# One branch of a graph-attention kernel moved from behind the epilogue to a place between the aggregation and the epilogue

## The chip, the cores and the metric

The kernel runs on all 8 NeuronCores of one Trainium2 chip. Each core computes 512 of the 4096 output rows, and no core talks to another. The time of a run is the device time of the slowest core in microseconds (us). A core has five engines, each with its own instruction stream: TensorE (PE for its products, PEld for its weight loads), VectorE (DVE), ScalarE (ACT), GpSimd (POOL) and SyncE (SP). They wait for each other through semaphores.

## The reference, cut to what matters

```python
h = relu(layernorm(x))                          # 4096 x 128
# the layer, for each row i of h:
logx = logmap0(h); Wx = logx[:, 1:] @ W_gcn
h_in = logmap0(proj(expmap0([0, Wx])))          # the same direction, its length clipped
h    = h_in @ W_att
e    = h @ a_att[:F] + (h @ a_att[F:]).T
att  = softmax(where(adj > 0, e, -9e15), axis=1)
emb  = proj(elu(att @ h))
out  = x + expmap0(sigmoid(logmap0(emb)))
```

The softmax over a row's neighbours j needs only the part of e that depends on j, since the other part is the same for the whole row.

## The kernel before, in words

**Front.** VectorE normalises the 32 tiles of 128 rows of x, TensorE transposes them and multiplies them by 23 probe columns of W_gcn, ScalarE squares and takes logarithms for the lengths. From these come a score per node and its weight.

**Aggregation.** In eight chunks of four tiles ScalarE scales and rounds the features (`scale`, `round_high`), VectorE turns the adjacency into masks (`masks`) and takes the low parts (`low`), and TensorE multiplies both parts by the masks (`neighbours`, L928, 64 products 128x512). Ahead of the last four of these products stand 32 small products that sum over all nodes (`sum_of_all`, L934; the semaphore `mean_made`). The last product raises `summed`.

**Guard.** The fast way assumes that no length was clipped and that no score is too far from the maximum. `bounds` (L618 to L620) and `guard` (L625 to L628) on VectorE test this after the last `low`: bounds on the squared length of each node, the sum of the 23 squared probes (`n2`), a flag per node (`bad`), and its maximum (`any_bad`, semaphore `bad_ready`). ScalarE makes the squared probes in two instructions (L370) after its last rounding.

**Epilogue.** `epilogue` on VectorE, `finish` on ScalarE and `outputs` on TensorE do the rest: the column sum `mcol` (L761) and its product (L966), the aggregate copied out of PSUM (L376), two halves of output products (L972, L977), ELU, a length, tanh, an exponential map and the store of `res` by SyncE.

**The branch.** After `outputs(0)` TensorE sums `any_bad` over the partitions (L983), VectorE makes the integer `flag` of it (L812), and each of the five engines loads the flag into a register (L985, L834, L404, L267, L231) and skips its general path unless the flag is set (L986, L835, L405, L268, L233). The general path does the aggregation again with a true row maximum and then the whole epilogue a second time (`turn` 1). With these inputs the flag is 0, so every engine jumps over its general path.

What sets the order of the work is the order in which the program is written: each engine runs its stream from top to bottom, and waits are written by hand. A general path stands in the stream where it is written, ahead of what follows it.

Of the kernel before, what the change touches and what calls it, by code (L numbers as in the profile page):

```python
# [20 lines left out]
P = 128  # L21
# [60 lines left out]
def layer(nc, x, adj, weights, out):  # L82
# [3 lines left out]
    with ctx:  # L86
# [102 lines left out]
        gen_args, gen_weights = sem("gen_args"), sem("gen_weights")  # L189

# [23 lines left out]
        def _(sp):  # L214
# [7 lines left out]
            def store(turn):  # L222

                for half in range(2):
                    sp.wait_ge(res_ready, 2 * turn + half + 1)
                    rows = res[:, half * HALF:(half + 1) * HALF, :].rearrange("p t f -> p (t f)")
                    sp.dma_start(out[:, half * HALF * F:(half + 1) * HALF * F], rows).then_inc(stored, 16)

            store(0)
            sp.wait_ge(flag_ready, 1)  # L230
            general = sp.value_load(flag[0:1, 0:1])  # L231
            sp.wait_ge(stored, 32)
            with sp.If(general > 0):  # L233
                store(1)
                sp.wait_ge(stored, 64)

        @block.gpsimd
        def _(pool):
# [21 lines left out]
            def inverse_roots(turn):  # L260

                pool.wait_ge(s2_ready, turn + 1)
                pool.tensor_tensor(einv[:, :], s2[:, :], minus_half[:, :], ALU.pow).then_inc(einv_ready, 1)  # L263

            inverse_roots(0)
            pool.wait_ge(flag_ready, 1)
            general = pool.value_load(flag[0:1, 0:1])  # L267
            with pool.If(general > 0):  # L268
                inverse_roots(1)

        @block.scalar
        def _(act):
# [33 lines left out]
            def logarithms(b):  # L306
                act.wait_ge(zz_ready, b + 1)
                step(act.activation(lw[:, batch(b)], zz[:, batch(b)], ACT.Ln, bias=1.0))
                act.activation(ew[:, batch(b)], lw[:, batch(b)], ACT.Exp, scale=-1.0).then_inc(lw_ready, 1)

# [48 lines left out]
            round_high(2)  # L359
            weights_of(1)  # L360
# [7 lines left out]
            for half in range(2):  # L368
                act.wait_ge(probed, (half + 1) * GROUPS // 2)
                act.activation(probe_sq[:, half * TILES // 2:(half + 1) * TILES // 2, :],  # L370
                               pProbe[half][:, :, 0:PROBES], ACT.Square).then_inc(probe_squared, 1)

            def finish(turn):
                act.wait_ge(summed, turn + 1)
# [3 lines left out]
                for half in range(2):  # L378
                    tiles = slice(half * HALF, (half + 1) * HALF)
                    act.wait_ge(m_ready, 2 * turn + half + 1)  # L380
                    act.activation(m[:, tiles, :], m[:, tiles, :], ACT.Exp).then_inc(ex_ready, 1)  # L381

                act.wait_ge(e_ready, 2 * turn + 2)
# [3 lines left out]
                act.wait_ge(length_ready, turn + 1)  # L387
                step(act.activation(root[:, :], X[:, 0:2 * OWN], ACT.Ln))
                act.activation(root[:, :], root[:, :], ACT.Exp, scale=0.5).then_inc(eroot_ready, 1)
                act.wait_ge(ez_ready, turn + 1)  # L390
                act.activation(elw[:, :], ez[:, :], ACT.Ln).then_inc(elw_ready, 1)
                act.preload_act_table_set("exp_and_others")  # L392
                act.wait_ge(ef_ready, turn + 1)
# [4 lines left out]
                act.wait_ge(n_ready, turn + 1)  # L398
# [3 lines left out]
            finish(0)  # L402
            act.wait_ge(flag_ready, 1)
            general = act.value_load(flag[0:1, 0:1])  # L404
            with act.If(general > 0):  # L405
                act.wait_ge(gen_args, 1)
                act.activation(logit, logit, ACT.Exp).then_inc(gen_weights, 1)
                act.preload_act_table_set("natural_log_exp_and_others")
                finish(1)

        @block.vector
        def _(dve):
            step, col_step = Chain(dve, dve_step), Chain(dve, column_step)
# [200 lines left out]
            def bounds():  # L614


                for b in range(2):
                    dve.tensor_scalar(pb[:, batch(b)], sq[:, length(b)], need[:, 0:1], None, ALU.mult)  # L618
                step(dve.tensor_scalar(far[:, :], dd[:, :], negD[:, 0:1], None, ALU.add))
                step(dve.tensor_tensor(far[:, :], far[:, :], far[:, :], ALU.mult))  # L620
# [420 lines left out]
```

## Time and profile before

| what | value |
| --- | --- |
| median of 3 runs | 63.69 us (63.63 to 64.26) |
| the profiled execution | 63.81 us, core spans 61.2 to 61.9 us |
| core shown (the slowest) | core 7, span 61.9 us |
| busy: PE / PEld / DVE / ACT / POOL | 41.2 / 29.9 / 48.2 / 37.9 / 7.6 us |
| last product of the aggregation to the end of the span | some 16.6 us of 61.9 |

The span runs from the first to the last instruction of a core. The time of the execution is 1.9 us longer than the longest span. DVE is the busiest engine, but the stretches differ: up to some 45 us all three compute engines are nearly full, behind that they wait for each other in turn.

### The profile page before, as it was taken

How to read it: one execution, taken by the hardware profiler on the slowest of the kernel's cores; microseconds unless marked ns; L12 is line 12 of the kernel's file. 1: busy time of each engine (PE TensorE's matmuls, PEld its weight loads, DVE VectorE, ACT ScalarE, POOL GpSimd, SP SyncE). 2: the span in 40 equal slices, each digit the busy share in tenths (PEclk: the TensorE clock that was granted, in tenths of full speed). 3: DMA queues.
4: the chain of work that ended last, by engine and by line, in shares of the span. 5: the costliest groups of instructions: out<-in, count | busy, mean ns of one | idle time of the engine just before them, and what ended most of it. 6: DMA issues, size and time to landing. Idle time of an engine off the chain costs nothing.

```text
span 61.9 us, 1034 instructions; the slowest of 8 cores (61.2 to 61.9 us)
## 1 busy us (share of the span) xinstructions
PE 41.2 (66%) x248; PEld 29.9 (48%) x248; DVE 48.2 (78%) x262; ACT 37.9 (61%) x143; POOL 7.6 (12%) x21
## 2 busy tenths in 40 slices
PE   0003949799999959999999999999999400000000
PEld 0003939699999959962344555444738300000000
DVE  0067399999989999999989999999965788492900
ACT  2506509398199986998959999997040345941000
POOL 5000099900000000300000300000000000016000
PEclk9999999999999999999999999999999855555555
DMA  0799999999999999999999940000000000000050
GB/s 0 185 143 282 267 344 262 208 161 159 156 180 164 161 159 169 164 164 180 172 175 161 167 77 0 0 0 0 11 0 0 0 0 0 0 0 0 11 167 19
DMA packets 2888, 6.92 MB, mean 112 GB/s; under 512 B 320, under 2 KB 832, under 8 KB 2880
## 3 DMA queue, kind: packets, MB, share of 16 engines
q0 software_dynamic: 1152, 4.19, 42.4%
q1 hardware_dynamic: 1584, 2.49, 15.1%
q10 hardware_dynamic: 144, 0.13, 0.6%
q8 instruction: 4, 0.07, 0.5%
q14 instruction: 4, 0.03, 0.3%
HBM read 10.75 MB, written 0.26 MB: 178 GB/s over the span
## 4 chain that ended last, share of the span: by engine, by line
DVE 45%; ACT 25%; PE 9%; DMA 7%; issue 4%; POOL 2%; SPq 1%; DVEq 0%; ACTq 0%
ACT sb_full L323 11%; DVE sb_stats L421 8%; DVE sb_z L425 7%; DMA sb_w_all<-weights 7%; ACT sb_arena L329 5%; PE bank L972 2%; PE bank L977 2%; ACT L392 2%; DVE sb_junk L805 2%; DVE sb_arena L611 2%; POOL sb_einv L263 2%; ACT sb_zT L292 2%; PE bank L885 2%; DVE sb_n L625 2%; PE bank L890 1%
## 5 line engine op out<-in xcount | busy, mean ns | idle before, releaser
L928 PE MATMUL bank<-sb_arena 128*128 128x512 bf16 x64 | 17.4, 424 | 0.0
L282 ACT ACTIVATE sb_arena<-sb_z 128x127 f32<-128x127 f32 x30 | 8.9, 298 | 5.2 <-DVE sb_z L425 5.2
L900 PEld LDWEIGHTS bank<-sb_probe,sb_zT 128*128 128x128 f32 x48 | 11.1, 333 | 0.0
L900 PE MATMUL bank<-sb_probe,sb_zT 128*128 128x24 f32 x48 | 10.5, 367 | 0.0
L421 DVE BATCH_NORM_STATS2 sb_stats<-sb_xs 128x6 f32<-128x128 f32 x32 | 7.6, 284 | 3.6 <-DMA sb_xs<-x 3.6
L323 ACT ACTIVATE sb_full<-sb_z,sb_gs 128x127 f32<-128x127 f32 x32 | 10.2, 389 | 0.2 <-DVE sb_gs L586 0.2
L928 PEld LDWEIGHTS bank<-sb_arena 128*128 128x128 f16 x64 | 6.2, 105 | 7.7 <-issue 1.9
L611 DVE TENSOR_SCALAR sb_arena<-sb_raw,sb_pw 128x512 bf16<-128x512 bf16 x32 | 9.6, 348 | 0.0
L885 PE MATMUL bank<-sb_idf,sb_z 128*128 128x128 f32 x32 | 8.8, 429 | 1.2 <-DVE sb_z L425 1.2
L425 DVE TENSOR_SCALAR sb_z<-sb_xs,sb_nmean 128x128 f32<-128x128 f32 x32 | 7.7, 286 | 0.1
L885 PEld LDWEIGHTS bank<-sb_idf,sb_z 128*128 128x128 f32 x32 | 6.8, 244 | 1.6 <-DVE sb_z L425 1.1
L602 DVE TENSOR_TENSOR sb_arena<-sb_full,sb_arena 128x508 f16<-128x508 f32 x8 | 5.5, 685 | 0.4
L282 ACT ACTIVATION_READ_ACCUMULATOR sb_arena<-sb_z 128x1 f32 x30 | 5.7, 190 | 0.0
L247 POOL DMA_DIRECT2D sb_raw<-adj x8 | 4.5, 597 | 6.3 <-DMA sb_xs<-x 6.3
L329 ACT ACTIVATE sb_arena<-sb_full 128x508 f16<-128x508 f32 x8 | 5.0, 622 | 0.2
L292 ACT ACTIVATE sb_zT<-bank 128x512 f32<-128x512 f32 (+1 forms) x8 | 4.6, 590 | 0.7 <-PE bank L885 0.7
L909 PE MATMUL bank<-sb_w_all 128*128 128x1 f32 x2 | 0.6, 349 | 5.6 <-DMA sb_w_all<-weights 5.6
L263 POOL TENSOR_TENSOR sb_einv<-sb_s,sb_minus_half 128x4 f32<-128x4 f32 x1 | 1.1, 1144 | 20.9 <-DVE sb_s L808 20.9
L909 PEld LDWEIGHTS bank<-sb_w_all 128*128 128x128 f32 x2 | 0.5, 314 | 5.6 <-issue 5.6
L257 POOL CAST sb_iqp<-sb_iq 128x16 f16<-128x16 f32 x2 | 0.6, 282 | 21.1 <-DVE sb_iq L594 21.1
L934 PEld LDWEIGHTS bank<-sb_iqp,sb_arena 128*128 128x128 f16 x64 | 2.4, 97 | 1.4 <-issue 0.5
L381 ACT ACTIVATE sb_m<-sb_m 128x256 f32<-128x256 f32 x2 | 0.8, 418 | 3.0 <-DVE sb_m L777 3.0
(133 smaller groups left out, 57.9 us busy)
## 6 DMA issues: line engine op xcount, KB each, us to landing
sb_raw<-adj POOLq DMA_DIRECT2D x8, 512.0 KB, 16.9
sb_xs<-x SPq DMA_DIRECT2D x7, 256.0 KB, 6.4
sb_w_all<-weights SPq DMA_DIRECT2D x1, 257.0 KB, 4.3
out<-sb_res SPq DMA_DIRECT2D x2, 128.0 KB, 2.3
sb_xs<-x ACTq DMA_DIRECT2D x1, 128.0 KB, 3.0
sb_xs<-x SPq DMA_DIRECT2D x1, 128.0 KB, 2.8
```

The lines of the kernel that those rows point to most:

```text
L247: pool.dma_start(raw[:, n * AT:(n + 1) * AT, :].rearrange("p t i -> p (t i)"), adj[n]).then_inc(adj_in[n], 16)
L282: last = act.activation(zsq[:, t, 1:F], z[:, t, 1:F], ACT.Square, accum_out=s[:, t:t + 1])
L292: act.activation(kept[:, g % 2, :], pZT[g % 2][:, :], ACT.Copy).then_inc(zT_ready, 1)
L323: last = act.activation(full[:, n % BUFFERS, k, 1:F], z[:, t, 1:F], ACT.Copy, scale=gs[:, t:t + 1])
L329: act.activation(ghi[:, n * CT:(n + 1) * CT, 1:F], full[:, n % BUFFERS, :, 1:F], ACT.Copy).then_inc(hi_ready, 1)
L421: return dve.bn_stats(stats[:, t, :], xs[:, t, :])
L425: dve.tensor_scalar(z[:, t, :], xs[:, t, :], nmean[:, t:t + 1], 0.0, ALU.add, ALU.max).then_inc(z_ready, 1)
L602: dve.tensor_tensor(glo[:, tiles, 1:F], full[:, n % BUFFERS, :, 1:F], ghi[:, tiles, 1:F], ALU.subtract).then_inc(lo_ready, 1)
L611: dve.tensor_scalar(mask[:, t, :], raw[:, t, :], 0.0, pw2[:, t:t + 1], ALU.is_gt, ALU.mult).then_inc(masks_ready, 1)
L885: last = pe.transpose(pZT[g % 2][:, t * P:(t + 1) * P], z[:, g * GT + t, :], idf[:, :])
L900: last = pe.matmul(pProbe[t // (TILES // 2)][:, t % (TILES // 2), :], zT[:, g % 2, k * P:(k + 1) * P], probe[:, :], start=True, stop=True)
L928: return pe.matmul(pAgg[:, :], features, edges, start=start and t == 0, stop=stop and t == TILES - 1)
```

## The change

- The guard is decided between the aggregation and a single epilogue. The general path of TensorE, ScalarE and VectorE now stands ahead of `outputs`, `finish` and `epilogue`, behind the branch on the flag, and no longer contains an epilogue of its own. SyncE and GpSimd have no branch any more.
- The two scalings and the distance test of `bounds` move from VectorE to GpSimd (five instructions, with the comparison that was part of L627), behind the second rounding of `iqp`.
- ScalarE squares the first half of the probes ahead of `weights_of(1)`, VectorE sums that half ahead of the masks of chunk 4, and the second half after the last `low`.
- The product of `any_bad` goes on TensorE between the 32 small products and the last four products of the aggregation. VectorE writes the flag right behind the guard and loads it before the epilogue.

In the diff the old general path and epilogue, which are the same lines with `turn` in them, are left out.

```diff
 @block.sync
-            store(0)
-            sp.wait_ge(flag_ready, 1)
-            general = sp.value_load(flag[0:1, 0:1])
+            for half in range(2):
+                sp.wait_ge(res_ready, half + 1)
...
             sp.wait_ge(stored, 32)
-            with sp.If(general > 0):
-                store(1)
-                sp.wait_ge(stored, 64)
 @block.gpsimd
+            pool.wait_ge(need_ready, 1)
+            pool.wait_ge(sq_ready, 2)
+            pool.wait_ge(d_ready, 2)
+            for b in range(2):
+                pool.tensor_scalar(pb[:, batch(b)], sq[:, length(b)], need[:, 0:1], None, ALU.mult)
+            step(pool.tensor_scalar(far[:, :], dd[:, :], negD[:, 0:1], None, ALU.add))
+            step(pool.tensor_tensor(far[:, :], far[:, :], far[:, :], ALU.mult))
+            pool.tensor_scalar(far[:, :], far[:, :], SPREAD ** 2, None, ALU.is_gt).then_inc(bounds_ready, 1)
+            pool.wait_ge(s2_ready, 1)
+            pool.tensor_tensor(einv[:, :], s2[:, :], minus_half[:, :], ALU.pow).then_inc(einv_ready, 1)
 @block.scalar
             round_high(2)
+            probe_squares(0)
             weights_of(1)
...
+            probe_squares(1)
+            act.wait_ge(flag_ready, 1)
+            general = act.value_load(flag[0:1, 0:1])
+            with act.If(general > 0):
+                act.wait_ge(gen_args, 1)
+                act.activation(logit, logit, ACT.Exp).then_inc(gen_weights, 1)
+                act.wait_ge(gen_summed, 1)
...
+            finish()
 @block.vector
             def guard():
                 dve.wait_ge(probe_squared, 2)
-                step(dve.tensor_reduce(n2[:, :], probe_sq[:, :, :], AX.X, ALU.add))
+                step(dve.tensor_reduce(n2[:, TILES // 2:TILES], probe_sq[:, TILES // 2:TILES, :], AX.X, ALU.add))
+                dve.wait_ge(bounds_ready, 1)
                 step(dve.tensor_tensor(bad[:, :], pb[:, :], n2[:, :], ALU.is_gt))
-                step(dve.scalar_tensor_tensor(bad[:, :], far[:, :], SPREAD ** 2, bad[:, :], ALU.is_gt, ALU.max))
+                step(dve.tensor_tensor(bad[:, :], far[:, :], bad[:, :], ALU.max))
                 dve.tensor_reduce(any_bad[:, :], bad[:, :], AX.X, ALU.max).then_inc(bad_ready, 1)
+                dve.wait_ge(bad_made, 1)
+                dve.tensor_scalar(flag[:, :], pFlag, 0.0, None, ALU.is_gt).then_inc(flag_ready, 1)
...
+            dve.wait_ge(probe_squared, 1)
+            dve.tensor_reduce(n2[:, 0:TILES // 2], probe_sq[:, 0:TILES // 2, :], AX.X, ALU.add)
             for n in range(SPLIT, CHUNKS):
...
-            bounds()
             guard()
+            dve.wait_ge(flag_ready, 1)
+            general = dve.value_load(flag[0:1, 0:1])
+            with dve.If(general > 0):
...
-                if turn == 0:
-                    dve.wait_ge(bad_made, 1)
-                    dve.tensor_scalar(flag[:, :], pFlag, 0.0, None, ALU.is_gt).then_inc(flag_ready, 1)
 @block.tensor
                     last.then_inc(mean_made, 1)
+                    pe.wait_ge(bad_ready, 1)
+                    pe.matmul(pFlag, ones[:, :], any_bad[:, :], start=True, stop=True).then_inc(bad_made, 1)
                 for t in range(n * CT, (n + 1) * CT):
                     last = neighbours(t, glo[:, t, :], mask[:, t, :], False, True)
             last.then_inc(summed, 1)
...
-            outputs(0)
-            pe.wait_ge(bad_ready, 1)
-            pe.matmul(pFlag, ones[:, :], any_bad[:, :], start=True, stop=True).then_inc(bad_made, 1)
             pe.wait_ge(flag_ready, 1)
             general = pe.value_load(flag[0:1, 0:1])
             with pe.If(general > 0):
...
-                outputs(1)
+            outputs()
```

On TensorE, behind the last high parts of chunk 7, the stream before reads as follows (`sb_W` and `sb_aggS` are the operands of the output products, `sb_any_bad` that of the flag's sum).

```order
L934 MATMUL bank<-sb_iqp,sb_arena 128x2 [waits q_stored,lo_ready]
L934 MATMUL bank<-sb_iqp,sb_arena 128x2 x31
L928 MATMUL bank<-sb_arena 128x512 x4
L966 MATMUL bank<-sb_W,sb_mcol 1x128 [waits mcol_ready]
L972 MATMUL bank<-sb_W,sb_aggS 128x128 [waits agg_ready]
...
L977 MATMUL bank<-sb_mW,sb_nrow 128x128
L983 MATMUL bank<-sb_any_bad,sb_ones 128x1 [waits bad_ready]
L985 TENSOR_LOAD sb_flag [waits flag_ready]
L986 COMPARE_AND_BRANCH
L992 MATMUL bank<-sb_idf,sb_z 128x128 [waits res_ready]
```

In the change the same place reads as follows.

```order
L922 MATMUL bank<-sb_iqp,sb_arena 128x2 x31
L949 MATMUL bank<-sb_any_bad,sb_ones 128x1 [waits bad_ready]
L916 MATMUL bank<-sb_arena 128x512 x4
L955 TENSOR_LOAD sb_flag [waits flag_ready]
L956 COMPARE_AND_BRANCH
L961 MATMUL bank<-sb_idf,sb_z 128x128 x4
...
L976 MATMUL bank<-sb_halves,sb_z 128x2 x31
L916 MATMUL bank<-sb_arena,sb_z 128x512 x32
L956 UNCONDITIONAL_BRANCH
L984 MATMUL bank<-sb_W,sb_mcol 1x128 [waits mcol_ready]
L990 MATMUL bank<-sb_W,sb_aggS 128x128 [waits agg_ready]
```

The sum of `any_bad` now stands ahead of the last four products, and the flag's load, the branch and the whole general path stand between those and the first output product.

On VectorE, from the last `low` of the aggregation on, the stream before reads:

```order
L602 TENSOR_TENSOR sb_arena<-sb_full,sb_arena 128x4x127 [waits hi_ready]
L618 TENSOR_SCALAR sb_pb<-sb_sq,sb_need 128x16 x2
L619 TENSOR_SCALAR sb_far<-sb_dd,sb_negD 128x32
L620 TENSOR_TENSOR sb_far<-sb_far 128x32 [waits dve_step]
L625 TENSOR_REDUCE sb_n<-sb_probe_sq 128x32 [waits probe_squared,dve_step]
L626 TENSOR_TENSOR sb_bad<-sb_pb,sb_n 128x32 [waits dve_step]
L627 SCALAR_TENSOR_TENSOR sb_bad<-sb_far,sb_bad 128x32 [waits dve_step]
L628 TENSOR_REDUCE sb_any_bad<-sb_bad 128x1 [waits dve_step]
L761 TENSOR_REDUCE sb_mcol<-bank 128x1 [waits mean_made]
```

In the change:

```order
L598 TENSOR_TENSOR sb_arena<-sb_full,sb_arena 128x4x127 [waits hi_ready]
L613 TENSOR_REDUCE sb_n<-sb_probe_sq 128x16 [waits probe_squared]
L615 TENSOR_TENSOR sb_bad<-sb_pb,sb_n 128x32 [waits bounds_ready,dve_step]
L616 TENSOR_TENSOR sb_bad<-sb_far,sb_bad 128x32 [waits dve_step]
L617 TENSOR_REDUCE sb_any_bad<-sb_bad 128x1 [waits dve_step]
L619 TENSOR_SCALAR sb_flag<-bank 128x1 [waits bad_made]
L744 TENSOR_LOAD sb_flag [waits flag_ready]
L745 COMPARE_AND_BRANCH
L750 COPY sb_zT<-bank 128x512 [waits gen_zT_made,summed]
```

The four instructions on `sb_pb` and `sb_far` are gone from here, the sum over the probes is half as wide, and the flag is made, loaded and branched on ahead of the column sum.

## Rows read from the trace of the kernel before

**Rows 1.** The cores: span from first to last instruction, mean granted TensorE clock.

```profile
core 7: 61.9 us, clock 0.896
```

**Rows 2.** The chain that ended last, 42 to 46 us: start us, us, what.

```profile
42.32 0.69 DVE sb_arena L602
...
43.70 0.93 DVE sb_n L625
...
44.65 0.20 DVE sb_bad L626
...
45.10 0.19 DVE sb_any_bad L628
45.29 0.08 DVE sb_mcol L761
...
45.41 0.38 PE bank L966 x2
...
45.80 0.71 PE bank L972 x4
```

**Rows 3.** Timeline of PE, 43 to 49 us: start us, us, engine, line, instruction, count.

```profile
43.49 0.94 PE L934 MATMUL bank<-sb_iqp,sb_arena 128*128 128x2 f16 x32
44.30 1.02 PE L928 MATMUL bank<-sb_arena 128*128 128x512 bf16 x4
...
47.72 0.71 PE L977 MATMUL bank<-sb_mW,sb_nrow 1*128 1x128 f32 x4
```

**Rows 4.** Instructions of line L986: TensorE's branch in cores 4, 5 and 7, ns min/median/max.

```profile
L986 PEldq COMPARE_BRANCH  x1: 3333/3333/3333, 56.2 to 56.2; - x1
L986 PEldq COMPARE_BRANCH  x1: 3880/3880/3880, 55.9 to 55.9; - x1
L986 PEldq COMPARE_BRANCH  x1: 3581/3581/3581, 56.5 to 56.5; - x1
```

**Rows 5.** The same view of lines L835 and L233: the branches of VectorE and SyncE.

```profile
L835 DVEq COMPARE_BRANCH  x1: 72/72/72, 58.3 to 58.3; - x1
L233 SPq COMPARE_BRANCH  x1: 45/45/45, 61.5 to 61.5; - x1
```

**Rows 6.** The DMA view of 57 to 59.3 us, then 43 to 46 us: queue, packets, MB.

```profile
q8 instruction: 1, 0.02, 2.9%
...
q8 instruction: 1, 0.02, 2.6%
```

**Rows 7.** Instructions of lines L885 (32 transposes) and L972 (4 f32 products).

```profile
L885 PE MATMUL bank<-sb_idf,sb_z x32: 417/421/472, 6.1 to 26.9; 128*128 128x128 f32 x32
L972 PE MATMUL bank<-sb_W,sb_aggS x8: 275/275/377, 45.8 to 47.5; 128*128 128x128 f32 x8
```

**Rows 8.** Line L985: TensorE's load of the flag.

```profile
L985 PEldq TENSOR_LOAD <-sb_flag x1: 487/487/487, 55.9 to 55.9; - x1
```

**Rows 9.** Timeline of ACT at 31.86 us and of POOL at 55.55 us.

```profile
31.86 0.31 ACT L313 ACTIVATE sb_pp<-sb_dd,sb_negD 128x16 f32<-128x16 f32 x1 [0.63 <-DVE sb_dd L441]
...
55.55 1.14 POOL L263 TENSOR_TENSOR sb_einv<-sb_s,sb_minus_half 128x4 f32<-128x4 f32 x1 [20.93 <-DVE sb_s L808]
```

**Rows 10.** Timeline of DVE, 35.5 to 37 us.

```profile
35.55 1.14 DVE L611 TENSOR_SCALAR sb_arena<-sb_raw,sb_pw 128x512 bf16<-128x512 bf16 x4
36.83 0.69 DVE L602 TENSOR_TENSOR sb_arena<-sb_full,sb_arena 128x508 f16<-128x508 f32 x1
```

**Rows 11.** Windows of cores 7 and 1: stretch, PE/PEld/DVE/ACT/POOL busy (count), PEclk, DMA.

```profile
48.80:49.20 0.40, 0.00 (x0) 0.00 (x0) 0.37 (x2) 0.00 (x0) 0.00 (x0) 0.86 0.00 0
49.20:53.00 3.80, 0.00 (x0) 0.00 (x0) 3.24 (x21) 2.09 (x7) 0.00 (x0) 0.50 0.00 0
...
47.70:48.40 0.70, 0.63 (x4) 0.47 (x2) 0.49 (x2) 0.31 (x1) 0.00 (x0) 0.59 0.00 0
```

**Rows 12.** Instructions of line L983 in core 1 (load, product), then in core 7 (product).

```profile
L983 PEld LDWEIGHTS bank<-sb_any_bad,sb_ones x2: 259/298/338, 47.8 to 47.9; 128*128 128x128 f32 x2
L983 PE MATMUL bank<-sb_any_bad,sb_ones x2: 344/348/352, 47.8 to 48.0; 128*128 128x1 f32 x2
...
L983 PE MATMUL bank<-sb_any_bad,sb_ones x2: 250/260/271, 48.4 to 48.5; 128*128 128x1 f32 x2
```

More of the change, by code:

```diff
@@ L220, in _ @@
                 sp.dma_start(xs[:, group(g), :].rearrange("p t f -> p (t f)"), x[g]).then_inc(x_in[g], 16)
[L222 to L227, printed above, removed]
-            store(0)
-            sp.wait_ge(flag_ready, 1)
-            general = sp.value_load(flag[0:1, 0:1])
+            for half in range(2):
+                sp.wait_ge(res_ready, half + 1)
+                rows = res[:, half * HALF:(half + 1) * HALF, :].rearrange("p t f -> p (t f)")
+                sp.dma_start(out[:, half * HALF * F:(half + 1) * HALF * F], rows).then_inc(stored, 16)
             sp.wait_ge(stored, 32)
-            with sp.If(general > 0):
-                store(1)
-                sp.wait_ge(stored, 64)
         @block.gpsimd
@@ L366, in _, with finish @@
                     keep_zT(GROUPS - 1)
[L368 to L374, printed above, removed]
+            probe_squares(1)
[5 more added lines that the diff above has]
+                act.wait_ge(gen_summed, 1)
+            def finish():
+                act.wait_ge(summed, 1)
                 for half in range(2):
@@ L771, in epilogue @@
                     tiles = slice(half * HALF, (half + 1) * HALF)
-                    dve.wait_ge(out_made, 2 * turn + half + 1)
+                    dve.wait_ge(out_made, half + 1)
                     step(dve.reciprocal(rden[:, tiles], pOut[half][:, :, 0]))
@@ L876, in _ @@
+            epilogue()
         @block.tensor
@@ L1007, in _, with outputs @@
                     last = pe.matmul(pMean, z[:, t, :], halves[:, :], start=(t == 0), stop=(t == TILES - 1))
-                last.then_inc(mean_made, 1)
+                last.then_inc(gen_mean_made, 1)
                 for t in range(TILES):
                     last = neighbours(t, z[:, t, :], logit[:, t, :], True, True)
-                last.then_inc(summed, 1)
-                outputs(1)
+                last.then_inc(gen_summed, 1)
+            def outputs():
+                pe.wait_ge(mcol_ready, 1)
+                pe.matmul(pMW, mcol[:, :], W2[:, :], start=True, stop=True).then_inc(mW_made, 1)
+                for half in range(2):
+                    pe.wait_ge(agg_ready, half + 1)
+                    for t in range(HALF):
+                        own = slice((half * HALF + t) * P, (half * HALF + t + 1) * P)
+                        pe.matmul(pOut[half][:, t, :], aggS[:, own], W2[:, :], start=(t == 0), stop=False)
+                    pe.wait_ge(nrow_ready, half + 1)
+                    pe.wait_ge(mW_ready, 1)
+                    for t in range(HALF):
+                        own = slice((half * HALF + t) * P, (half * HALF + t + 1) * P)
+                        last = pe.matmul(pOut[half][:, t, :], nrow[:, own], mW[:, :], start=False,
+                                         stop=(t == HALF - 1))
+                    last.then_inc(out_made, 1)
+            outputs()
 def kernel(**inputs):
```

167 lines of the change are left out of this document (66 added, 101 removed).

## The prediction

> **What bounds the kernel now.** I read the cores first, then the chain that ended last, the timeline of TensorE (PE), the instructions of the branch lines one by one, and the granted clock by stretches. The slowest core is core 7, span 61.9 us [rows 1]; its execution took 63.81 us, 0.12 above the median of 63.69, so the sum is made against 63.81 and then lowered by 0.12. In the chain the reader is to see that the last `low` ends at 43.01 (42.32 + 0.69), that guard and column sum follow on VectorE up to 45.37, and that the output products begin at 45.41 [rows 2]. This looks as if the guard held the path. The timeline of PE says otherwise: from 43.49 PE does the 32 small products and from 44.30 the last four products of the aggregation, which end at 45.32 [rows 3]. The first output product on the aggregate (L972, 45.80) needs that sum anyway. So the guard on VectorE costs the path at most 0.1 us now. From 45.41 to 48.43 the output products are the path (the last group begins at 47.72 and takes 0.71 [rows 3]), and behind them the epilogue.
>
> **The branch.** Now it costs nothing, since it stands at the end of each stream. But its rows show what it takes. On VectorE it is 72 ns, on SyncE 45 ns [rows 5]. On TensorE it is 3.33, 3.88 and 3.58 us in cores 4, 5 and 7 [rows 4]; those two are the shortest and the longest of the eight cores. In core 7 it lasts from 56.5 to 60.0, and one packet of an instruction queue (q8, 0.02 MB) moves in that time; a packet of the same queue moves at 43 to 46 us, while PE runs straight on without a gap [rows 6]. I read this so: instructions are fetched in pieces, ahead of an engine that runs straight on; a jump over more than has been fetched waits for a piece.
>
> How far does TensorE jump? A transpose leaves one product record, with one weight load (32 for 32), an f32 product two of each (8 for 4) [rows 7]. The general path before has 36 transposes and 106 products: 36x2 + 106x4 = 496 records. Without the nine output products there are 97: 72 + 388 = 460. That is 7% less, and the jump begins some 40 records earlier in the stream. A piece of 0.02 MB is small beside such a jump, so I expect the fetch to remain, with its duration of core 7, 3.58 us, bounds 3.33 and 3.88 [rows 4].
>
> The Trainium skill speaks on both sides here. "Runtime: NRT & Kernel Launch", section "Instruction fetch mechanics", says that a taken branch out of the window of two pages forces a fetch, and that TensorE's memory holds 2048 instructions; by the rule the wait stays, by the 2048 it would not be there, and the sum would be that of the first rival. "Advanced Engine Details and Errata", section "Control Flow Timing", gives about 108 ns for a compare-and-branch, which leads to the same rival. The rows of TensorE [rows 4] agree with neither of these two figures.
>
> **Part by part, on core 7.**
> - *Guard on VectorE.* The sum over half the probes is bounded by half and the whole of 0.93 [rows 2]; I take 0.55, a little over half, since a part is fixed. It can begin at about 42.93, where the instruction behind `low` begins now. Three steps follow; from 44.65 to 45.29 they take 0.64 [rows 2]. `bad_ready` comes at 42.93 + 0.55 + 0.02 + 0.64 = 44.14, before PE is through with the small products at 44.28. So PE does not wait for it; with the upper bound it would wait 0.2.
> - *Sum of the flag on PE.* 0.25 in core 7 for the second of its two f32 passes [rows 12], some 0.2 to 0.38 in all ahead of the last four products: `summed` moves from 45.32 to about 45.53. By itself this would be paid; it hides under the branch below. The sum is out at 44.66, VectorE writes the flag (about 0.18 with its start) at 44.84.
> - *Load and branch.* PE loads the flag in 0.49 [rows 8]: 44.87 to 45.36. It branches at 45.42, and with 3.58 [rows 4] the first output product starts at 49.06, where it started at 45.41 [rows 2]. L972 waited 0.07 of its 0.38 behind it [rows 2] for the copy of the aggregate, a wait that falls away, since ScalarE has copied by then. **Term: +3.6** (3.3 to 3.95). The same loads and branches on VectorE and ScalarE last under 0.7 and lie under it, as do the column sum and the copies. All output products are queued behind the branch, and `finish` and `epilogue` wait for them.
> - *TensorE's clock.* In core 7 the granted clock is 0.86 of full speed on the mean of 48.8 to 49.2 and 0.5 (1.2 of 2.4 GHz) behind that, and in core 1 it falls between 47.7 and 48.4, both right after their output products [rows 11]. In the change PE stands idle from 45.5 to 49.06 instead, so I expect the fall ahead of the output products or in their course. At the low level the load of core 1 takes 338 ns where the first, still partly at the high one, takes 259, and its product 352 where core 7 has 250 [rows 12]: a factor of 1.4. Of the 3.02 us of output products that makes +1.2; at twice the time for the pass work alone (18 passes of some 0.107) it would be +1.9, with the gaps doubled too some +2.4. Zero if the clock holds until they are through. I take **+1.5**, as the slowest of eight cores will be one that fell early, bounds 0 to 2.4.
> - *ScalarE.* The squares of the first half go into a stretch in which ScalarE sits idle for 0.63 us [rows 9]; they take about 0.4 and cost nothing. The cover is thin, but what stands behind it waits for VectorE.
> - *VectorE ahead of chunk 4.* The added half sum occupies some 0.45. The masks from 35.55 are issued by 36.6, and the next `low` starts at 36.83 [rows 10], so 0.2 is hidden at once; the rest is made up over the following chunks, where `low` waits again for ScalarE's rounding.
> - *GpSimd.* Five short instructions; even at 1.14 each [rows 9] they are done by 41 us, long before 43.5. If they were late, the guard would be, and PE ahead of its last four products.
> - *Tails.* SyncE no longer branches behind the stores: 0.045 [rows 5] and the way to it. **Term: -0.1** (0 to -0.2). The end of the other engines' branches lies under the stores.
>
> Sum: 63.81 + 3.6 + 1.5 - 0.1 = 68.8, against the median 68.7. **Forecast 68.7 us**, 8% slower.
>
> **Rivals.**
> - *The jump finds its target.* If the shorter jump ends in what has been fetched, TensorE's branch takes 0.05 to 0.07 as on the other engines [rows 5]. The output products then begin when VectorE has loaded the flag, branched and summed the column, about 45.7 instead of 45.41, and 0.25 remains behind that: 63.69 + 0.25 - 0.1 = 63.8, no change. For it: 460 records instead of 496, and the four other engines. Against: eight cores out of eight wait over 3.3 us now, and 460 records are still most of that distance. It decides at the length at which the target lies within the fetched pieces. 8%. For faster by over 1% something else must fall away too, such as the 0.1 of the guard and a luckier tail; the rows show no more than some 0.3 of it. 2% of the chance.
> - *The target is fetched, but the piece ends within the output products.* Then a part of them runs at 45.6, and the rest waits for the next piece, which is asked for at the jump, so until about 49. Of the 3.0 us of output products 1 to 2.5 are then done: 3.6 - (1 to 2.5) leaves +1.1 to +2.6, 64.8 to 66.3 with a high clock, up to 67 with a low one. For it: the target shifts by some 80 records. 8%.
> - *The fetch waits for another one.* A packet moves at 43 to 46 us as well [rows 6]. If the jump has to wait until that piece is done, up to 1.2 us are added: 69.9, and over 70.4 with the whole loss of the clock. 4%.
>
> **Numbers.** The forecast's own case has 78%: from 63.69 + 3.3 + 0 - 0.2 = 66.8 to 63.69 + 3.95 + 2.4 = 70.0, and a little more where PE waits for the guard. The range of 66.4 to 70.4 takes in this case, a part of the second rival and most of the third, and leaves out the first, some 15 in 100. A measurement of this kernel tells a change from none at about 1%, 0.64 us. Slower by over 1%: 78 + 8 + 4 and a remainder of 1, 0.91. Within 1%: 0.07. Faster: 0.02.
>
> **What would show it.** In the changed profile: TensorE's branch lasts over 3.3 us and begins near 45.4; a packet of the instruction queue moves in it; the first output product starts at about 49; the chain of waits passes through PE's branch; granted clock 0.5 during output products that take 4 to 5.4 us instead of 3.0; the guard is through by 44.2 and the last `low` ends at about 43.0 as before. Wrong if the branch takes under 0.2 (then 63.8), if the clock stays at 1.0 through the products (67.2), or if the last `low` comes later than 43.3, which would mean that the moved squares or the half sum are not hidden.

## The result, and the profile after

The changed kernel takes **68.94 us** (median of 5, 68.61 to 69.24) against 63.69: ratio 1.079, 95% interval 1.075 to 1.083. The forecast was 68.7. The total was met, but two terms of the sum were not: the clock cost more than was put down for it, and the tail gave back more.

First the cores of the changed kernel (span, mean granted clock), the shortest and the slowest, and from its page the granted clock in 40 slices of the span:

```profile
core 2: 65.4 us, clock 0.873
core 5: 66.8 us, clock 0.854
...
PEclk9999999999999999999999999999655555555555
```

The slowest core is 4.9 us longer than the 61.9 of [rows 1]; the executions themselves took 68.61 and 63.81, 4.8 apart. Next, the timeline of core 5 from the last `low` to the output products, and the last work of VectorE (start us, us, engine, line, instruction, in brackets the idle time ahead of it and what ended it):

```profile
42.29 0.69 DVE L598 TENSOR_TENSOR sb_arena<-sb_full,sb_arena 128x508 f16<-128x508 f32 x1
42.90 0.53 DVE L613 TENSOR_REDUCE sb_n<-sb_probe_sq 128x16 f32<-128x368 f32 x1
...
43.91 0.19 DVE L617 TENSOR_REDUCE sb_any_bad<-sb_bad 128x1 f32<-128x32 f32 x1
...
44.16 0.38 PE L949 MATMUL bank<-sb_any_bad,sb_ones 128*128 128x1 f32 x2
...
44.40 1.02 PE L916 MATMUL bank<-sb_arena 128*128 128x512 bf16 x4
44.58 0.16 DVE L619 TENSOR_SCALAR sb_flag<-bank 128x1 int32<-128x1 f32 x1 [0.47 <-PE bank L949]
...
48.93 0.59 PE L984 MATMUL bank<-sb_W,sb_mcol 128*1 128x128 f32 x2 [3.51 <-issue]
...
49.45 1.23 PE L990 MATMUL bank<-sb_W,sb_aggS 128*128 128x128 f32 x4
...
52.91 1.22 PE L995 MATMUL bank<-sb_mW,sb_nrow 1*128 1x128 f32 x4
...
63.52 1.13 DVE L857 SCALAR_TENSOR_TENSOR sb_res<-sb_sg,sb_esh,sb_xs 128x127 f32<-128x127 f32 x4
```

The last `low` begins at 42.29, as before [rows 2]; all that was moved ahead of it is hidden. The guard is through at 44.10, the flag is written at 44.74, and the aggregation ends at 45.42. Then TensorE stands idle for 3.51 us, for which the view names no releaser ("issue"). What it does there shows in the instructions of the flag's load and of the branch (lines L955 and L956, ns min/median/max):

```profile
L955 PEldq TENSOR_LOAD <-sb_flag x1: 486/486/486, 44.8 to 44.8; - x1
...
L956 PEldq COMPARE_BRANCH  x1: 3554/3554/3554, 45.3 to 45.3; - x1
```

The DMA view of core 5 from 45.3 to 48.9 shows one packet in that time, in the thirteenth of 40 slices, so at 46.4 us, 1.1 behind the start of the branch; TensorE goes on 2.5 us after that:

```profile
DMA  0000000000007000000000000000000000000000
...
q8 instruction: 1, 0.02, 1.8%
```

The output products themselves are slower: 1.22 us a group, where [rows 3] have 0.71. Windows of core 5 (stretch, length, busy time and count of PE, PEld, DVE, ACT, POOL, then PEclk, DMA share, GB/s) give the reason, the clock at its low level of 1.2 GHz from the first product on:

```profile
45.30:48.90 3.60, 0.12 (x1) 0.00 (x0) 0.16 (x1) 0.66 (x2) 0.00 (x0) 0.78 0.02 5
48.90:54.10 5.20, 5.17 (x18) 3.79 (x18) 1.57 (x6) 0.42 (x1) 0.00 (x0) 0.50 0.02 3
```

At the end of the span something was won. VectorE's last work and the row of the output stores (KB each, us from issue to landing) in the kernel before, then the stores in the changed one:

```profile
57.81 1.13 DVE L827 SCALAR_TENSOR_TENSOR sb_res<-sb_sg,sb_esh,sb_xs 128x127 f32<-128x127 f32 x4
...
out<-sb_res SPq DMA_DIRECT2D x2, 128.0 KB, 2.3
...
out<-sb_res SPq DMA_DIRECT2D x2, 128.0 KB, 1.7
```

From VectorE's end to the end of the span it was 61.9 - 58.94 = 2.96, and is 66.8 - 64.65 = 2.15. Slowest core against slowest core the difference of the spans is now made up:

| stretch | before (core 7) | after (core 5) | difference | put down in the sum |
| --- | --- | --- | --- | --- |
| to the first output product | 45.41 | 48.93 | +3.5 | +3.6 |
| output products | 3.02 | 5.20 | +2.2 | +1.5 |
| from there to VectorE's end | 10.51 | 10.52 | 0 | 0 |
| from there to the span's end | 2.96 | 2.15 | -0.8 | -0.1 |
| span | 61.9 | 66.8 | +4.9 | +5.0 |

The wait of 3.35 to 3.73 us at the branch stands in all eight cores. The output products take 5.2 us in five of them; in cores 0, 2 and 3, where the clock falls only within the first group, they take 4.6 to 4.7, against 2.9 to 3.0 before. The profiled execution is the fastest of the five although its cores 4 to 7 are some 1.1 us longer than cores 0 to 3, at a lower granted clock; in the other four executions the slowest core has 67.1 to 67.4, so the sum of the table is not owed to that difference.

### The profile page after: what moved, and what is told of

It reads as the page before. It is cut to its first block, busy times and chain, and to the rows that moved or that the text cites. A ratio compares the mean times of both kernels' runs of the same rounds, so it can differ in the third digit from the quotient of the medians.

```text
span 66.8 us, 1034 instructions; the slowest of 8 cores (65.4 to 66.8 us)
## 1 busy us (share of the span) xinstructions
PE 43.3 (65%) x248; PEld 31.4 (47%) x248; DVE 47.6 (71%) x259; ACT 37.8 (57%) x143; POOL 9.9 (15%) x26
## 4 chain that ended last, share of the span: by engine, by line
issue 39%; DVE 34%; DMA 9%; ACT 5%; POOL 4%; POOLq 2%; PE 1%; SPq 1%; DVEq 0%; ACTq 0%
DMA sb_xs<-x 9%; DVE sb_stats L417 8%; DVE sb_z L421 7%; DVE sb_arena L607 3%; POOLq L86 2%; POOL sb_pb L257 2%; ACT sb_full L322 2%; PE bank L878 1%; DVE sb_res L857 1%; DVE sb_m L428 1%; DVE sb_h L428 1%; DVE sb_nmean L625 1%; DVE sb_arena L598 1%; DVE sb_nmean L629 1%; ACT sb_arena L328 1%
## 5 line engine op out<-in xcount | busy, mean ns | idle before, releaser
L916 PE MATMUL bank<-sb_arena 128*128 128x512 bf16 x64 | 16.9, 408 | 0.1
L984 PE MATMUL bank<-sb_W,sb_mcol 128*1 128x128 f32 x2 | 0.6, 398 | 3.5 <-issue 3.5
```

Source lines behind the costliest of these rows:

```text
L916: return pe.matmul(pAgg[:, :], features, edges, start=start and t == 0, stop=stop and t == TILES - 1)
```

## The experiments

Three questions were put: is it the length of TensorE's jump that costs the 3.5 us; does the idle time bring the low clock; and what shortened the tail? Each run is compared with runs of the kernel before on the same chip.

### The length of the jump: `e1_short`, `e2_middle`

In both, TensorE's branch stays where the change puts it, and the untaken general path behind it is cut, from 460 records to 136 and to 396.

```diff
# e1_short, against the changed kernel
-                    for k in range(GT):            # products of a group, 8 groups
+                    for k in range(1):
-                for t in range(TILES):             # pMean
+                for t in range(3):
-                for t in range(TILES):             # neighbours
+                for t in range(4):
# e2_middle: only the last loop, range(16)
```

> The changed kernel with TensorE's general path cut from 460 records to 136 (3 of 32 sums, 4 of 32 aggregation products, 8 of 32 length products are left; these inputs never take that path, so the output is not touched). Theory (a jump past what has been fetched waits for a fetch): TensorE's branch falls from 3.35-3.73 us to under 0.2, the output products begin near 45.7 instead of 48.9, the granted clock stays at 1.0 through them, and the time is 63.7 to 64.2. Rival A (a taken branch of TensorE costs 3.4 us whatever its length, for instance because its queue has to empty): no change, 68.9. Rival B (the price grows with the distance): 3.5 x 136/460 = 1.0, some 65 us.

Measured: 63.44 us, ratio 0.994 (0.991 to 0.998), below the expected 63.7 to 64.2. The span ends 2.1 to 2.2 us after VectorE's last work here, instead of 2.8 to 3.2; the runs on the tail below take that up.

> The changed kernel with TensorE's general path cut from 460 records to 396 (16 of the 32 aggregation products of the path not taken are left out). Theory: if the target lies in the piece whose fetch is seen at 43.5 to 44.3 us, the branch waits only until that piece is usable, 2.5 us behind the start of its packet as in the branch of the changed kernel, so until about 46.6: a branch of 0.5 to 1.5 us and 64.5 to 66.5 us. If the target still lies past it: 3.4 and 68.9. Rival A (any taken branch of TensorE): 3.4 and 68.9. Rival B (price by distance): 3.5 x 396/460 = 3.0 and 68.3.

Measured: 66.31 us, ratio 1.036 (1.028 to 1.043). The branch of core 7 in `e1_short`, then of cores 5 and 4 in `e2_middle`, the shortest and the longest of its eight:

```profile
L956 PEldq COMPARE_BRANCH  x1: 219/219/219, 45.4 to 45.4; - x1
...
L956 PEldq COMPARE_BRANCH  x1: 1056/1056/1056, 45.7 to 45.7; - x1
L956 PEldq COMPARE_BRANCH  x1: 1621/1621/1621, 45.0 to 45.0; - x1
```

The same branch at the same place takes 0.22, 1.1 to 1.6 or 3.3 to 3.7 us with 136, 396 or 460 records to jump. It is neither the branch as such nor a price by distance. With 396 records the wait ends at 46.1 to 46.8, 2.3 to 2.8 us after the start of the packet that begins at 43.4 to 44.4 anyway, and no other packet of that queue begins until the branch is over; so the target lies in the piece that is already under way. With 460 it lies behind it, and the packet is only asked for by the jump. The Trainium skill ("Runtime: NRT & Kernel Launch", section "Instruction fetch mechanics") says that a taken branch out of a window of two pages waits for the fetch of its target's page; 219 ns at 136 records and 3.3 us at 460 agree with that.

`e2_middle` also shows the clock's price inside one execution. Its first output product, in core 6 and in core 4, and the last group of each (timeline):

```profile
46.71 0.59 PE L984 MATMUL bank<-sb_W,sb_mcol 128*1 128x128 f32 x2 [1.27 <-DVE sb_mcol L796]
...
50.68 1.22 PE L995 MATMUL bank<-sb_mW,sb_nrow 1*128 1x128 f32 x4
...
46.72 0.38 PE L984 MATMUL bank<-sb_W,sb_mcol 128*1 128x128 f32 x2 [1.57 <-issue]
...
48.95 0.71 PE L995 MATMUL bank<-sb_mW,sb_nrow 1*128 1x128 f32 x4
```

Both start at the same time; the core that has fallen to the low clock ends its products at 51.90, the other at 49.66. Their spans are 64.5 and 62.4.

### The same branch, with the far side behind: `e3_general_last`

Complete: only the two sides of TensorE's branch are exchanged, so that the usual path goes straight on into the output products and jumps over the general path behind them.

```diff
-            with pe.If(general > 0):
+            with pe.If(general < 1):
+                outputs()
+            with pe.Else():
                 ...                                 # general path
-            outputs()
+                outputs()
```

> The changed kernel with the two sides of TensorE's branch exchanged: the output products stand right behind the branch, the general path (with output products of its own) behind them, so that TensorE falls through and jumps only after its last product. Nothing is left out. Theory: the branch ahead of the output products takes under 0.2 us, the jump of some 500 records behind them takes over 3 us and lies beside the epilogue; time 63.7 to 64.2, with the clock at 1.0 through the output products. Rival A (the branch instruction itself is slow on TensorE, taken or not): 68.9. Rival C (the early flag, its load and the product of any_bad ahead of the last four products cost as such, 1 us or more): 64.7 or more.

Measured: 63.41 us, ratio 0.995 (0.992 to 0.998), half a per cent faster than before and again below the expected 63.7 to 64.2, with the same short tail. Line L973 in core 7 has two branch records, one ahead of the products and one behind them:

```profile
L973 PEldq COMPARE_BRANCH  x2: 92/1792/3493, 45.7 to 47.4; - x2
```

The near one takes 92 ns, the far one 3.5 us, and that now lies beside the epilogue, in which TensorE has nothing to do.

### The same length on another engine: `e6_long_scalar`

Back to `e1_short`, with 500 copies of one element put into ScalarE's untaken path.

```diff
             with act.If(general > 0):
+                for _ in range(500):
+                    act.activation(junk[0:1, 0, 0:1], junk[0:1, 0, 0:1], ACT.Copy)
```

> e1_short with 500 one-element copies added to ScalarE's general path, which is not taken. Theory (the length of the jump, not the engine): ScalarE's branch, 45 ns with a path of two instructions, takes over 2.5 us, its copy of the aggregate starts at about 48 instead of 45.5, TensorE's output products wait for it (its own branch under 0.2), and the time is 66.5 to 69. Rival A (it is a property of TensorE): ScalarE's branch stays under 0.1 us, and the time is that of e1_short.

Measured in a single execution: 66.94 us. ScalarE's branch in core 6, then from its timeline the first work behind it, and the product of TensorE that needs it:

```profile
L371 ACTq COMPARE_BRANCH  x1: 50/50/50, 45.5 to 45.5; - x1
...
47.90 0.66 ACT L381 ACTIVATE sb_aggS<-bank 128x256 f32<-128x256 f32 x2 [5.08 <-issue]
...
48.34 0.71 PE L992 MATMUL bank<-sb_W,sb_aggS 128*128 128x128 f32 x4 [1.96 <-ACT sb_aggS L381]
```

The time is as expected, so a far jump costs on ScalarE too. But the branch's own record is 50 ns, where over 2.5 us were expected: here the wait stands behind it, 2.4 us until 47.90, in which nothing but one packet of another instruction queue (q14) moves. The low values in [rows 5] therefore don't prove that a jump was near. They show only what the record holds.

### The clock: `e4_idle`, `e5_busy`

Both start from the kernel before; no branch is moved. The output products wait for some GpSimd work; in `e5_busy` TensorE meanwhile does products that nobody uses.

```diff
# both, GpSimd
+            pool.wait_ge(summed, 1)
+            for _ in range(3):
+                step(pool.tensor_tensor(late[:, :], ones[:, 0:OWN], minus_half[:, :], ALU.pow))
+            pool.tensor_copy(late[:, 0:1], late[:, 1:2]).then_inc(late_ready, 1)
# TensorE, ahead of outputs(0); the first three lines only in e5_busy
+            pe.wait_ge(mcol_ready, 1)
+            for t in range(16):
+                pe.matmul(bank[7][:, :], ghi[:, t, :], mask[:, t, :], start=True, stop=True)
+            pe.wait_ge(late_ready, 1)
```

> The kernel before, complete, with one wait added: TensorE's output products wait for three GpSimd powers (1.14 us each) and a copy that begin when the aggregation is through. TensorE stands idle for some 3.7 us, and no branch is moved. Theory (the lost clock comes from the idle time): the output products begin at about 49.1, run at the low clock in most cores, 1.22 us a group instead of 0.71, and the time is 63.7 + 3.7 + (1.6 to 2.2) = 69.0 to 69.6. Rival (the products after the moved branch were slow because their instructions had just been fetched, and idle time alone does nothing to them): groups of 0.71, 63.7 + 3.7 = 67.4.

Measured: 69.69 us, ratio 1.095 (1.088 to 1.102).

> As the kernel with the added wait, but TensorE does 16 products of 128x512 in the time in which it would stand idle; their result is used by nothing. Theory: the clock stays high, the groups of output products take 0.71, and the time is 67.2 to 67.9, below the idle one by the price of the clock, 1.6 to 2.2. Rival (the clock falls at its time whatever TensorE does, after the load of the aggregation): groups of 1.22 here too, and the same 69 to 69.6 as with idle time.

Measured: 67.26 us, ratio 1.054 (1.048 to 1.060). The timelines of the slowest cores, two rows of `e4_idle` (core 3) and then three of `e5_busy` (core 5):

```profile
48.58 0.58 PE L972 MATMUL bank<-sb_W,sb_mcol 128*1 128x128 f32 x2 [3.60 <-POOL sb_late L264]
49.09 1.22 PE L978 MATMUL bank<-sb_W,sb_aggS 128*128 128x128 f32 x4
...
45.40 3.63 PE L989 MATMUL bank<-sb_arena 128*128 128x512 bf16 x16 [0.37 <-DVE sb_mcol L767]
...
48.96 0.38 PE L972 MATMUL bank<-sb_W,sb_mcol 128*1 128x128 f32 x2
49.27 0.71 PE L978 MATMUL bank<-sb_W,sb_aggS 128*128 128x128 f32 x4
```

After 3.6 us of idle time the groups take 1.22, after 3.6 us of products 0.71, with the first output product at 48.58 and 48.96. All output products take 5.2 us in six cores of `e4_idle` and 4.6 in cores 5 and 7, where the clock falls in their course; in `e5_busy` they take 2.9 in every core. The mean granted clock is 0.85 to 0.87 and 0.90 to 0.92. So the price of the clock is some 2.2 us; the times are 2.4 apart by the medians of four executions each and 2.0 in the two profiled ones, as `e5_busy` starts its products 0.3 later behind the last `low`. Freshly fetched code is not needed for the loss, since no far jump stands ahead of these products.

### The tail: `e7_no_sync_branch`, `e8_short_late`

Two parts of the kernel before that the change also takes from the end of the span: SyncE's load and branch behind the stores, and TensorE's far jump beside them.

```diff
# e7_no_sync_branch, against the kernel before
             store(0)
-            sp.wait_ge(flag_ready, 1)
-            general = sp.value_load(flag[0:1, 0:1])
             sp.wait_ge(stored, 32)
-            with sp.If(general > 0):
-                store(1)
-                sp.wait_ge(stored, 64)
# e8_short_late, against the kernel before: TensorE's general path
-                    for k in range(GT):            # transposes, then products
+                    for k in range(1):
-                for t in range(TILES):             # pMean, then neighbours
+                for t in range(3):                 # range(4) for neighbours
```

> The kernel before without SyncE's part of the guard: no load of the flag, no branch and no second store behind the first (the second store of the general path is left out). In the changed kernel and its two variants the span ends 2.1 to 2.25 us after VectorE's last instruction, before 2.8 to 3.2; the prediction gave the tail 0.1. Theory A (the stores land late because TensorE's far jump has its instruction packets moved at the same time, 2.3 to 2.4 us from issue to landing against 1.7 to 1.8): SyncE's part costs at most 0.1, landing stays at 2.3, 63.6 to 63.8. Theory B (SyncE's own load and branch are the tail): landing seems 1.7, and 63.0 to 63.2.

Measured: 63.77 us, ratio 1.000 (0.997 to 1.002), landing 2.3.

> The kernel before with TensorE's untaken general path cut from 496 records to 124 (the general path computes only a part of its products); SyncE's load and branch stay. Theory A (instruction packets of the far jump collide with the output stores): TensorE's late branch takes about 0.2 us instead of 3.3 to 3.9, no q8 packet moves beside the stores, they land in 1.7 to 1.8 us instead of 2.3, the span ends 2.2 to 2.4 us after VectorE's last instruction, and the time is 63.0 to 63.3. Theory B (the tail is SyncE's load and branch): 63.6 to 63.8, landing at 2.3.

Measured: 63.83 us, ratio 1.000 (0.997 to 1.002). TensorE's late branch in core 7 is as short as it should be, and the stores, from the DMA view of the same core, land no earlier:

```profile
L986 PEldq COMPARE_BRANCH  x1: 219/219/219, 56.0 to 56.0; - x1
...
out<-sb_res SPq DMA_DIRECT2D x2, 128.0 KB, 2.4
```

Both theories fell. What the two runs and the kernel before still have in common, and the changed one lacks, is a packet of q14 between the packets of the stores, at 59 us, 1.1 to 1.7 us behind VectorE's branch at its end (L835), which jumps over some 109 instructions. In the changed kernel the last q14 packet is through 6 us or more ahead of the stores.

### The tail: `e10_short_vector`, `e11_late_vector_jump`, `e12_later_vector_jump`

The first shortens VectorE's jump in the kernel before to 34 instructions. The other two take `e3_general_last`, whose stores land early, and put a late jump of VectorE in, first without and then with a load of the flag ahead of it. Two measures of landing must be kept apart. The rows of the views count from a store's issue to its semaphore, as the median of the two stores; the three expectations, and the ranges given with the runs here, count from the second issue to the end of the last store packet, which is some 0.4 us less than that store's own landing.

```diff
# e10_short_vector, against the kernel before: VectorE's general path
             with dve.If(general > 0):
-                ...                                 # 109 instructions
+                ...                                 # 34 of: dve.memset(junk[0:1, 0, 0:1], 0.0).then_inc(s, 1)
# e11_late_vector_jump, against e3_general_last
             epilogue()
+            with dve.If(general > 0):
+                for _ in range(250):
+                    dve.memset(junk[0:1, 0, 0:1], 0.0)
# e12_later_vector_jump, against e11_late_vector_jump
+            again = dve.value_load(flag[0:1, 0:1])
-            with dve.If(general > 0):
+            with dve.If(again > 0):
```

> The kernel before with VectorE's untaken general path cut to 34 one-element writes (they raise the semaphores; the general path is not computed); SyncE's branch and TensorE's far jump stay. In the kernel before, without SyncE's branch, and with TensorE's short late path alike, one 8 KB packet of queue q14 moves at 59 us, some 1.1 to 1.7 us after VectorE's last branch and between the packets of the two output stores, and the last store lands 2.0 to 2.4 us after its issue; where no such packet moves (general path behind the products) 1.4. Theory C (VectorE's far jump fetches that packet, and it holds back the stores): no q14 packet at 59, landing 1.4 to 1.5, the span ends 2.2 to 2.3 us after VectorE's last work, 63.1 to 63.3. Rival D (the packet is ScalarE's, or the stores are late for another reason): packet and landing as before, 63.7 to 63.9.

Measured: 63.05 us, ratio 0.988 (0.984 to 0.992). The DMA view of core 7 between the first packet of the stores and the last: the kernel before (59.24 to 61.11), then `e10_short_vector` (58.51 to 59.64):

```profile
q1 hardware_dynamic: 288, 0.26, 41.8%
q8 instruction: 1, 0.02, 4.1%
q14 instruction: 1, 0.01, 2.4%
...
q1 hardware_dynamic: 288, 0.26, 67.4%
```

The same 288 packets of the stores (q1) go out in 1.87 us with a q14 packet among them and in 1.13 without; over the cores it is 1.7 to 2.0 and 1.06 to 1.14. A q14 packet still comes in `e10_short_vector`, but only when the stores are nearly or wholly through (59.74 in core 7): the run moves the packet and does not remove it. SyncE's branch and TensorE's far jump are there in both. The q8 packet is not the cause, as `e8_short_late` has none and the same landing.

> The kernel with the general path behind the output products on TensorE, complete, and behind VectorE's last instruction a second branch on the register that it has loaded long before, over 250 one-element writes that are not executed. No flag is loaded late and no other engine has a late jump. Theory C: a q14 packet moves some 1.1 us after the branch, the last store lands 2.0 to 2.3 us after its issue instead of 1.4, 64.0 to 64.2. Rival D: no such change, 63.4 to 63.5.

Measured: 63.45 us, ratio 0.994 (0.991 to 0.997), so nothing was lost, and the expected 64.0 to 64.2 missed. The packet did come, but too early. Core 7 ahead of the first packet of the stores (58.1 to 58.69):

```profile
q14 instruction: 1, 0.01, 4.4%
```

It begins at 58.21 and is through at 58.63, and the stores begin at 58.69. Hence the last run, which moves only the time of the packet.

> As the kernel with the second VectorE branch over 250 writes, but VectorE loads the flag again ahead of that branch, as in the kernel before; nothing waits for this load. Without it the branch stood at 57.2 to 57.9, the q14 packet moved 0.8 to 1.1 us behind it and was through when the first packets of the stores began, and the landing stayed at 1.40 to 1.48 us after the issue: the time did not change. With the load the branch stands some 0.8 us later, at about 58.2. Theory C (the packet costs when it falls between those of the stores): packet at about 59.3, landing 2.0 to 2.3 us after the second issue, 64.0 to 64.2. Rival E (it cost only in the kernel before, for a reason not yet found): packet at 59.3, landing 1.4 to 1.5, 63.4 to 63.5.

Measured: 63.71 us, ratio 0.999 (0.997 to 1.001), 0.3 above `e3_general_last` by the medians, which come from two chips (ratio 0.995, 0.992 to 0.998); about half of what was expected. The packet begins between 0.17 us ahead of the first packet of the stores and 0.18 behind it, instead of 0.2 to 0.6 behind it as in the kernel before, and the last store packet ends 1.5 to 1.8 us after the second issue. Core 6, where the packet comes latest, between its first and its last packet of the stores (59.28 to 60.78), with the landing of the second store by the same view, to its semaphore (2.4 to 2.8 in the kernel before):

```profile
q1 hardware_dynamic: 287, 0.26, 52.5%
q14 instruction: 1, 0.01, 1.3%
...
out<-sb_res SPq DMA_DIRECT2D x1, 128.0 KB, 2.3
```

So over four positions of the same packet (none or behind the stores, through before they start, at their start, among them) the last store packet ends 1.4, 1.4 to 1.5, 1.5 to 1.8, 2.0 to 2.3 us after the second issue. `e3_general_last` has no such packet at its end, and with a late far jump of VectorE it has one, whose time moves with the jump. That the jump brings the packet, and that the stores are late when it falls among them, is shown; why 8 KB hold them back for so long is not.

### One step more: `e9_column_first`

Complete, on `e3_general_last`: VectorE sums the mean column ahead of its load of the flag; the general path sums it again, and its output products wait for that.

```diff
+            def mean_column():
+                dve.wait_ge(mean_made, 1)
+                dve.tensor_reduce(mcol[:, :], pMean, AX.X, ALU.add).then_inc(mcol_ready, 1)
...
             guard()
+            mean_column()
             dve.wait_ge(flag_ready, 1)
...
                 dve.wait_ge(gen_mean_made, 1)
+                mean_column()
...
             def epilogue():
-                dve.wait_ge(mean_made, 1)
-                dve.tensor_reduce(mcol[:, :], pMean, AX.X, ALU.add).then_inc(mcol_ready, 1)
```

> The kernel with the general path behind the output products on TensorE, complete, and one step moved in it: VectorE sums the mean column ahead of its load of the flag instead of behind its branch. There VectorE sat idle for 0.84 us ahead of that sum and TensorE 0.37 for it. Theory: the first output products start 0.2 us earlier (from there the copy of the aggregate on ScalarE sets the start), 63.2. Rival: the copy alone sets it already, no change, 63.4.

Measured: 63.15 us, ratio **0.990** (0.986 to 0.994): a complete version that beats both kernels, 1% below the kernel before and 8% below the changed one. The gain over `e3_general_last` (0.995) is of the expected size, but their intervals overlap, so the times alone do not show that step. The traces do: from the start of the last `low` to the end of the output products it takes 6.43 to 6.49 us in the eight cores of `e3_general_last` and 6.22 to 6.23 in those of `e9_column_first`, 0.2 less in each.

## Why the prediction was right, and where it was not

- **Guard and flag on their way: right.** `bad_ready` was put at 44.14, the flag at 44.84 and the branch at 45.42; measured 44.10, 44.74 and 45.3. The half sum takes 0.53 (put at 0.55), the product 0.38, the upper end of its 0.2 to 0.38.
- **The stall: right.** Put at 3.58 (3.33 to 3.88), measured 3.35 to 3.73 over the cores, the first output product at 48.93 instead of 49.06. The reading behind it, that a jump over more than has been fetched waits for a piece, held in `e1_short`, `e2_middle`, `e3_general_last` and `e6_long_scalar`. Two arguments around it were weak. The short branches of the other engines [rows 5], counted for the first rival, say little, as ScalarE's 50 ns with a wait of 2.4 us behind them shows. And a piece is not small beside such a jump: with 396 records, 64 fewer, the target already lies in the piece under way (`e2_middle`). That 460 still lay beyond it was nearer than the prediction knew, and in part luck.
- **TensorE's clock: right in kind, too small.** The step put down +1.5 (0 to 2.4); the products took 2.2 us more in the slowest core, as in four others, and 1.6 to 1.7 more in the three cores in which the clock fell within them. The failing step is the factor of 1.4: it came from products of one column and their loads [rows 12], taken just when the clock was falling. The groups themselves go from 0.71 to 1.22, a factor of 1.7. The measured +2.2 lies between the prediction's two other bounds, 1.9 and 2.4, and `e4_idle` against `e5_busy` gives 2.2 in the products as well.
- **Tails: sign right, size wrong.** Put at -0.1 (0 to -0.2), measured -0.8. The step counted instructions behind the stores, and SyncE's load and branch are worth nothing (`e7_no_sync_branch`, ratio 1.000). It overlooked what a jump sets going beside the stores: behind VectorE's late far jump a packet moves among theirs. The view of [rows 6] ends at 59.3 us; in core 7 that packet begins at 59.47.
- The last two errors, +0.7 and -0.7, cancel. That the total of 68.7 comes within 0.3 us of the measured 68.94, better than its terms, is luck.
- **Moves put at nothing: right.** In core 5, VectorE's added half sum and GpSimd's first and last step (timeline):

```profile
34.58 1.20 POOL L257 TENSOR_SCALAR sb_pb<-sb_sq,sb_need 128x16 f32<-128x16 f32 x2
35.59 0.52 DVE L735 TENSOR_REDUCE sb_n<-sb_probe_sq 128x16 f32<-128x368 f32 x1
...
36.56 0.42 POOL L260 TENSOR_SCALAR sb_far<-sb_far 128x32 f32<-128x32 f32 x1
```

- GpSimd is through at 37.0, 6 us before the guard needs it, and the last `low` is no later.
- **What would show it: one item missed.** The chain of waits does not name TensorE's branch. It shows the wait as "issue", as does the timeline; the instructions of the branch's line were needed.
- **The rival in which the jump finds its target** was put at 63.8 and no change. `e1_short` is this case made real: 63.44, below before, for the same overlooked tail. The price of flag and column sum ahead of the products was 0.4 instead of 0.25: from the start of the last `low` to the first output product it takes 3.5 us in `e1_short` and 3.1 before.
- **The two other rivals** did not come. In core 5 the output products follow each other from 48.93 to 54.13 without a second wait, and the packet that begins at 44.1 is through at 45.0, ahead of the one for the jump at 46.4.

## What to carry to other kernels

A branch costs what its far side makes of the instruction fetch, so put the usual path straight behind it and let the jump fall where its engine has nothing to do: the same guard costs +8% in one order of the two sides and gains 0.5% in the other. Count the time for which an idle TensorE leaves its next products at the low clock as a term of its own, from groups of the same shape at both levels. And look at what moves beside the last stores: here a late jump of VectorE brought an instruction packet there, while TensorE's late jump cost nothing (`e8_short_late`).

## What the runs showed of the hardware that was not expected

- An untaken path of 136, 396 or 460 TensorE records behind one and the same branch costs 0.22, 1.1 to 1.6 or 3.3 to 3.7 us; a branch that is not taken 0.09 (`e3_general_last`). From the packet's start to the next instruction it is 2.3 to 2.8 us, though the packet itself lasts about 1.
- TensorE's wait stands in the branch's record (3554 ns); ScalarE's stands behind a record of 50 ns, as idle time without a releaser.
- With one packet of 8 KB among them the 288 packets of the stores take 1.87 us instead of 1.13 (core 7 of the kernel before and of `e10_short_vector`).
